# A gated cross-attention block on one core: values for four quads from four buffers, the first norm in place with its statistics on VectorE, and a new order of the work

## The chip, the cores and the metric

The kernel runs on one core of a Trainium2 chip. The metric is the device time of one execution in microseconds (us). The core's engines are TensorE (PE in the profile, its weight loads PEld), VectorE (DVE), ScalarE (ACT), GpSimd (POOL) and SyncE (SP), which here only issues transfers. Each engine works through its own list of instructions in the order written, and waits on semaphores for the others.

## The reference

There are 128 sequences of 128 tokens with 256 features, and as many context tokens.

```python
x = x + tanh(g_xattn) * attention(layernorm(x), ctx, ctx)      # 16 heads of 16, softmax, biases
x = x + tanh(g_ffn) * ffn(layernorm(x))
# ffn: 256 -> 2 x 704 -> 256, h = silu(gate) * up; every linear layer of it takes its
# input and its weights after a quantisation to FP4 and back, in blocks of 16 with one scale
# layernorm: (x - mean) / sqrt(var + 1e-5)
```

## The kernel before

The sequences are worked in 64 groups of two (BATCHES = 2), so a group is 256 tokens. A group goes through the stages one after the other: load, first norm, transposes, query, key and value products, a trip of q and k through memory to get the operands of the scores by head, scores and their row maximum, transposed scores, exponential, values, head normalisation, output product and residual, second norm, quantisation of x, gate and up products, quantisation of h, down product, result, store.

The kernel is a software pipeline. Every engine runs a loop over `it` from 0 to GROUPS + DEPTH, and in one iteration it does each stage for another group: `group(it, behind)` is the group it - behind, or nothing at the two ends. The order of the calls within an iteration is written out by hand for each engine, and so is the number of iterations that a stage stands behind. In the middle 56 iterations every stage has a group; the first eight fill the pipeline and the last eight drain it.

The precision of the products is made up of parts: a float32 operand is split into a high part (ScalarE, `high`, `hidden_high`) and a low part (VectorE, `low_part`, `hidden_low`), and a product is three matmuls for each 128 rows (`product`, L892). Scores use q and k in three bfloat16 parts each: `project` (ScalarE, L545), `split_1`, `split_2` (GpSimd, L443, L447), `second_part` (ScalarE, L550).

The PSUM memory has eight banks: two for the scores (`s_bank`), one for transposed scores (`st_bank`), one for values and the transposed row maximum (`pv_bank`), and four that everything else takes in turn (`ring`). The list RING has the uses of an iteration in their order on TensorE, each with the semaphore that says that its bank has been read; `wait_bank` makes a use wait for the one four places before it.

What the change touches:

- *Values* (`values`, L977). The scores of a sequence come in four quads of four heads. `scores_T` (L959) makes one quad in `st_bank`, `exponential` (L616) writes it to one of PR_BUFS = 3 buffers `pr`, and `values(g, pair)` multiplies two quads at once, 16 matmuls each with 32 columns of `va`. `take_oT` copies `pv_bank` when both pairs of a sequence are there.
- *First norm.* ScalarE makes the sum of x (`sums`, L564) and, after GpSimd's `minus_mean` (L429), the sum of squares (`squares`, L570); GpSimd's `scale_of_squares` (L434, L437, L439) makes scale and shift; ScalarE's `normalise` (L556) writes `xn`, which TensorE transposes (`xn_T`, L914). The second norm does the same with `x1` and `xn2`.
- *Order.* The lists of all five engines, and RING.
- *Transfers* (SyncE). `load_x` waits for the norm of the group two before; `send_q`, `send_k` write the parts of q and k to memory, `load_ops` reads them back by head in nine transfers. `take_mT` on ScalarE (L581) sends the transposed row maximum to three more rows of the scores' operand.

Of the kernel before, what the change touches and what calls it, by code (L numbers as in the profile page):

```python
# [5 lines left out]
P = 128  # L6
# [8 lines left out]
BATCHES = 2  # L15
# [3 lines left out]
DEPTH = 8  # L19
# [10 lines left out]
PR_BUFS = 3  # L30
# [7 lines left out]
def flamingo_block(nc, x, ctx_tokens, g_xattn, g_ffn, w_q, b_q, w_k, b_k, w_v, b_v, w_o, b_o, w_gate, w_up, w_down, out):  # L38
# [14 lines left out]
    with ExitStack() as ctx:  # L53
# [16 lines left out]
        minus_half = sb("minus_half", [P, 2])  # L70
        bq_t = sb("bq_t", [P, KD])
# [16 lines left out]
        sum1 = sb("sum1", [P, BATCHES])  # L88
        squares1 = sb("squares1", [P, BATCHES])
# [10 lines left out]
        xn = sb("xn", [P, BATCHES, D])  # L100
# [116 lines left out]
        def group(it, behind):  # L217
# [5 lines left out]
        RING = [(1, xnT_lo, 1, 1),  # L223
                (6, gu_read, 4, 3),
                (6, gu_act, 8, 6),
                (1, cT_lo, 1, 1),
                (6, gu_read, 4, 4),
                (1, qf_ready, 4, 4),
                (8, o_ready, 1, 1),
                (7, hqT_lo, 4, 1),  # L230
                (7, hqT_lo, 4, 2),
                (4, attn_ready, 2, 1),
                (1, kf_ready, 4, 4),
                (4, attn_ready, 2, 2),
                (5, xqT_lo, 1, 1),
                (1, v_ready, 1, 1),
                (7, hqT_lo, 4, 4),
                (4, aT_lo, 1, 1),
                (5, gu_read, 4, 1),
                (5, gu_act, 8, 2),  # L240
                (4, x1_ready, 1, 1),
                (5, gu_read, 4, 2)]
        XNT, GU3, GU4, CT, GU5, QP, DN, HT0, HT1, OT0, KP, OT1, XQT, VP, HT2, AT, GU0, GU1, OP, GU2 = range(20)
# [60 lines left out]
        def _(sp):  # L304
# [79 lines left out]
            for it in range(ITERS):  # L384
                if (g := group(it, 0)) is not None:
                    load_x(g)
                if (g := group(it, 2)) is not None:
                    send_k(g, 0)
                if (g := group(it, 0)) is not None:
                    load_c(g)  # L390
                if (g := group(it, 2)) is not None:
                    send_k(g, 1)
                if (g := group(it, 2)) is not None:
                    send_q(g, 1)
                if (g := group(it, 2)) is not None:
                    send_q(g, 2)
                if (g := group(it, 2)) is not None:
                    send_k(g, 2)
                if (g := group(it, 2)) is not None:
                    load_ops(g)  # L400
                if (g := group(it, 1)) is not None:
                    send_q(g, 0)
                if (g := group(it, 8)) is not None:
                    store(g)
                if (g := group(it, 4)) is not None:
                    load_residual(g)
# [4 lines left out]
        def _(pool):  # L411
# [6 lines left out]
            nc.gpsimd.memset(minus_half[:], -0.5).then_inc(ident0, 1)  # L418
            nc.gpsimd.memset(mparts[:], 0.0).then_inc(ident0, 1)
# [5 lines left out]
            pool.wait_ge(ident0, 4)  # L425
# [56 lines left out]
            for it in range(ITERS):  # L482
                if (g := group(it, 6)) is not None:
                    product_C(g, 0)
                if (g := group(it, 5)) is not None:
                    block_scale(qx, xq_steps, g)
                if (g := group(it, 0)) is not None:
                    minus_mean(g, sum1, neg, ln1, ln1_scale)
                if (g := group(it, 6)) is not None:
                    product_A(g, 1)  # L490
                if (g := group(it, 6)) is not None:
                    product_C(g, 1)
                if (g := group(it, 3)) is not None:
                    split_max(g, 1)
                if (g := group(it, 1)) is not None:
                    split_1(qf, qparts, q_split, g, qf_ready)
                if (g := group(it, 0)) is not None:
                    scale_of_squares(g, squares1, var_e, neg, rstd, shift, ln1, ln1_scale, xn_ready)
                if (g := group(it, 1)) is not None:
                    split_1(kf, kparts, k_split, g, kf_ready)  # L500
                if (g := group(it, 1)) is not None:
                    split_2(qf, qparts, q_split, g)
                if (g := group(it, 6)) is not None:
                    block_scale(qh, hq_steps, g)
                if (g := group(it, 4)) is not None:
                    add_bias(g)
                if (g := group(it, 1)) is not None:
                    split_2(kf, kparts, k_split, g)
                if (g := group(it, 5)) is not None:
                    product_A(g, 0)  # L510
                if (g := group(it, 4)) is not None:
                    minus_mean(g, sum2, neg2, ln2, ln2_scale)
                if (g := group(it, 2)) is not None:
                    split_max(g, 0)
                if (g := group(it, 4)) is not None:
                    scale_of_squares(g, squares2, var_e2, neg2, rstd2, shift2, ln2, ln2_scale, xn2_ready)

        @block.scalar
        def _(act):
# [53 lines left out]
            def take_oT(g, b):  # L573
                act.wait_ge(pv_ps, 4 * g + 2 * b + 2)
# [37 lines left out]
            def exponential(g, q):  # L612
                n = 8 * g + q
                act.wait_ge(st_ps, n + 1)
                wait_from(act, pv_ps, (n - PR_BUFS) // 2 + 1)
                nc.scalar.activation(pr[:, n % PR_BUFS], st_bank[:].rearrange("p (h t) -> p h t", h=4), ACT.Exp).then_inc(p_ready, 1)  # L616

            def take_v(g):
                act.wait_ge(v_ps, g + 1)
                wait_from(act, pv_ps, 4 * (g - VA_BUFS + 1))  # L620
# [3 lines left out]
            for it in range(ITERS):  # L624
                if (g := group(it, 4)) is not None:
                    exponential(g, 3)
                if (g := group(it, 6)) is not None:
                    gate_up_C(g, 0)
                if (g := group(it, 4)) is not None:
                    exponential(g, 4)  # L630
                if (g := group(it, 5)) is not None:
                    act.wait_ge(x1_ready, g + 1)
                    sums(g, x1[:, g % X1_BUFS], xn2, sum2, ln2, ln2_scale, xqT_ps)
                if (g := group(it, 1)) is not None:
                    high(xnT[0][:], XNT, xnT_ps, g + 1, q_ps, g, xnT_hi)
                if (g := group(it, 6)) is not None:
                    gate_A(g, 1)
                if (g := group(it, 5)) is not None:
                    squares(g, x1[:, g % X1_BUFS], xn2, squares2, neg2, ln2, ln2_scale)
                if (g := group(it, 4)) is not None:  # L640
                    exponential(g, 5)
                if (g := group(it, 4)) is not None:
                    take_oT(g, 0)
                if (g := group(it, 0)) is not None:
                    act.wait_ge(x_loaded[g % 2], 16 * (g // 2) + 16)
                    sums(g, x_in[:, g % 2], xn, sum1, ln1, ln1_scale, xnT_ps)
                if (g := group(it, 6)) is not None:
                    up_A(g, 1)
                if (g := group(it, 1)) is not None:
                    high(cT[0][:], CT, cT_ps, g + 1, v_ps, g, cT_hi)  # L650
                if (g := group(it, 5)) is not None:
                    normalise(xn2, x1[:, g % X1_BUFS], ln2_scale, rstd2, shift2, g, xqT_ps, xn2_ready)
                if (g := group(it, 3)) is not None:
                    take_mT(g, 0)
                if (g := group(it, 6)) is not None:
                    gate_up_C(g, 1)
                if (g := group(it, 4)) is not None:
                    exponential(g, 6)
                if (g := group(it, 1)) is not None:
                    project(QP, qf, qparts, bq_t, 0.25, q_ps, q_split, q_out, qf_ready, g)  # L660
                if (g := group(it, 4)) is not None:
                    exponential(g, 7)
                if (g := group(it, 7)) is not None:
                    hidden_high(g, 0)
                if (g := group(it, 7)) is not None:
                    hidden_high(g, 1)
                if (g := group(it, 0)) is not None:
                    squares(g, x_in[:, g % 2], xn, squares1, neg, ln1, ln1_scale)
                if (g := group(it, 3)) is not None:
                    exponential(g, 0)  # L670
                if (g := group(it, 4)) is not None:
                    take_oT(g, 1)
                if (g := group(it, 1)) is not None:
                    project(KP, kf, kparts, bk_t, 1.0, k_ps, k_split, k_out, kf_ready, g)
                if (g := group(it, 3)) is not None:
                    exponential(g, 1)
                if (g := group(it, 3)) is not None:
                    take_mT(g, 1)
                if (g := group(it, 5)) is not None:
                    high(xqT[0][:], XQT, xqT_ps, g + 1, gu_ps, 6 * g, xqT_hi)  # L680
                if (g := group(it, 1)) is not None:
                    second_part(qf, qparts, q_split, g)
                if (g := group(it, 1)) is not None:
# [482 lines left out]
```

## Time and profile before

| | |
|---|---|
| median of 3 runs | 2017.43 us (2016.87 to 2022.02) |
| the profiled execution | 2021.09 us, its span 2019.3 us |
| TensorE busy | 1888.7 us, 94% of the span |
| VectorE busy | 1787.1 us, 89% |
| ScalarE busy | 1470.7 us, 73% |
| GpSimd busy | 1179.9 us, 58% |
| transfers | 226 MB, 112 GB/s |
| granted clock of TensorE, mean over the span | 0.973 |

The span runs from the first to the last instruction in the profile, and the execution's time is 1.8 us longer. Busy time is the sum of the instructions' durations without overlap; consecutive instructions of an engine overlap a little, and the ends of matmuls are modelled. In the rows below the times are microseconds from the span's start, unless a column says ns; the engine is followed by the line of the kernel, the operation, what it writes and reads with its shape, and how many instructions are merged in the row. In brackets stands the idle time before it and what ended it.

### The profile page before, as it was taken

How to read it: one execution, taken by the hardware profiler on the slowest of the kernel's cores; microseconds unless marked ns; L12 is line 12 of the kernel's file. 1: busy time of each engine (PE TensorE's matmuls, PEld its weight loads, DVE VectorE, ACT ScalarE, POOL GpSimd, SP SyncE). 2: the span in 40 equal slices, each digit the busy share in tenths (PEclk: the TensorE clock that was granted, in tenths of full speed). 3: DMA queues.
4: the chain of work that ended last, by engine and by line, in shares of the span. 5: the costliest groups of instructions: out<-in, count | busy, mean ns of one | idle time of the engine just before them, and what ended most of it. 6: DMA issues, size and time to landing. Idle time of an engine off the chain costs nothing.

```text
span 2019.3 us, 50508 instructions
## 1 busy us (share of the span) xinstructions
PE 1888.7 (94%) x18232; PEld 1632.6 (81%) x18232; DVE 1787.1 (89%) x2606; ACT 1470.7 (73%) x3861; POOL 1179.9 (58%) x1740
## 2 busy tenths in 40 slices
PE   1568999999999999999999999999999999999996
PEld 1457888888888888888888888888888888888876
DVE  6236999999999999999999999999999999999997
ACT  1567877777877777777778777777777787777652
POOL 2235665666566666656666666666566656666551
PEclk6788999999999999999999999999999999999998
DMA  2465555455545555554555455545555554555300
GB/s 87 102 126 117 116 121 121 119 116 118 126 112 121 119 123 115 119 125 116 117 119 126 109 124 119 126 112 118 125 118 115 119 126 112 123 117 115 80 23 22
DMA packets 206471, 226.33 MB, mean 112 GB/s; under 512 B 27280, under 2 KB 193680, under 8 KB 193936
## 3 DMA queue, kind: packets, MB, share of 16 engines
q1 hardware_dynamic: 199696, 221.53, 48.2%
q8 instruction: 147, 2.41, 0.6%
q10 hardware_dynamic: 6528, 1.57, 0.4%
q14 instruction: 100, 0.82, 0.2%
HBM read 154.34 MB, written 67.11 MB: 110 GB/s over the span
## 4 chain that ended last, share of the span: by engine, by line
PE 71%; DVE 22%; DMA 2%; ACT 2%; issue 2%; SPq 1%; POOL 0%; ACTq 0%; DVEq 0%; POOLq 0%
PE ring L892 49%; PE ring L914 6%; PE s_bank L989 4%; PE st_bank L959 4%; DVE hqT L736 4%; PE pv_bank L977 4%; DVE qx_c L726 3%; DVE x L806 2%; DVE xn L732 2%; DVE xn L719 2%; PE ring L1009 2%; PE ring L932 1%; DVE qx_v L722 1%; DMA qs<-mT 1%; DVE qx_v L728 1%
## 5 line engine op out<-in xcount | busy, mean ns | idle before, releaser
L892 PE MATMUL ring<-wguT,xqT 128*128 128x512 f32 (+1 forms) x2304 | 581.2, 388 | 0.7 <-DVE xqT L736 0.7
L892 PEld LDWEIGHTS ring<-wguT,xqT 128*128 128x128 f32 x2304 | 401.3, 190 | 48.3 <-DVE xqT L736 1.9
L616 ACT ACTIVATE pr<-st_bank 128x512 f32<-128x512 f32 x512 | 307.1, 600 | 149.0 <-PE st_bank L959 147.2
L783 DVE TENSOR_REDUCE mneg<-s_bank 128x8 f32<-128x1024 f32 x256 | 310.1, 1211 | 53.0 <-PE s_bank L989 53.0
L429 POOL TENSOR_SCALAR neg<-sum 128x2 f32<-128x2 f32 x128 | 114.8, 897 | 255.1 <-ACT xn L564 250.5
L892 PE MATMUL ring<-wdT,hqT 128*128 128x256 f32 x1920 | 252.2, 284 | 0.0
L892 PEld LDWEIGHTS ring<-wdT,hqT 128*128 128x128 f32 x1920 | 240.2, 190 | 0.0
L959 PE MATMUL st_bank<-qs,ks 99*128 99x128 bf16 x2048 | 204.1, 222 | 17.5 <-DMA qs<-mT 12.2
L467 POOL TENSOR_TENSOR h<-u,yh 128x512 f32<-128x512 f32 x128 | 170.8, 1335 | 46.0 <-issue 41.9
L959 PEld LDWEIGHTS st_bank<-qs,ks 99*128 99x128 bf16 x2048 | 124.9, 99 | 78.0 <-issue 52.9
L989 PE MATMUL s_bank<-ks,qs 96*128 96x128 bf16 x2048 | 159.4, 221 | 10.3 <-DMA ks<-k_scr 8.5
L977 PE MATMUL pv_bank<-pr,va 128*32 128x128 f32 x4096 | 166.3, 280 | 0.5 <-ACT mT L581 0.5
L719 DVE SCALAR_TENSOR_TENSOR h<-h,qh_r 128x1408 f32<-128x1408 f32 x66 | 164.7, 2496 | 0.1
L599 ACT ACTIVATE u<-ring 128x192 f32<-128x192 f32 x128 | 42.4, 331 | 160.9 <-PE ring L892 107.6
L989 PEld LDWEIGHTS s_bank<-ks,qs 96*128 96x128 bf16 x2048 | 129.9, 99 | 30.1 <-issue 17.6
L736 DVE TENSOR_TENSOR hqT<-ring,hqT 128x512 fp32r<-128x512 f32 (+2 forms) x256 | 134.6, 547 | 22.0 <-ACT hqT L610 20.9
L977 PEld LDWEIGHTS pv_bank<-pr,va 128*32 128x32 f32 x4096 | 96.9, 109 | 46.6 <-issue 24.2
L437 POOL TENSOR_TENSOR rstd<-var_e,minus_half 128x2 f32<-128x2 f32 x128 | 116.5, 910 | 19.5 <-POOL var_e L434 0.9
L608 ACT ACTIVATE hqT<-ring 128x512 fp32r<-128x512 f32 (+2 forms) x256 | 110.5, 487 | 21.5 <-PE ring L1009 20.2
L447 POOL TENSOR_TENSOR qparts<-qf,qparts 128x512 bf16<-128x512 f32 x64 | 74.5, 1163 | 88.0 <-ACT qparts L550 88.0
L443 POOL TENSOR_TENSOR kf<-kf,kparts 128x512 f32<-128x512 f32 x64 | 74.4, 1162 | 84.6 <-ACT kf L545 84.6
L713 DVE TENSOR_REDUCE qh_amax<-h 128x88 f32<-128x1408 f32 x66 | 106.2, 1610 | 16.5 <-DMA gf<-in_g_ffn_dram 16.5
(135 smaller groups left out, 4759.3 us busy)
## 6 DMA issues: line engine op xcount, KB each, us to landing
ks<-k_scr SPq DMA_DIRECT2D x384, 128.0 KB, 6.8
q_scr<-qparts SPq DMA_DIRECT2D x384, 64.0 KB
k_scr<-kparts SPq DMA_DIRECT2D x384, 64.0 KB
qs<-q_scr SPq DMA_DIRECT2D x64, 384.0 KB, 4.7
x_in<-in_x_dram SPq DMA_DIRECT2D x64, 256.0 KB, 3.0
c_in<-in_ctx_dram SPq DMA_DIRECT2D x64, 256.0 KB, 2.9
qs<-q_scr SPq DMA_DIRECT2D x64, 256.0 KB, 5.3
x<-in_x_dram SPq DMA_DIRECT2D x64, 256.0 KB, 2.7
```

The costliest lines, as they stand in the source:

```text
L429: nc.gpsimd.tensor_scalar(minus[:], sums[:], -1.0 / D, None, ALU.mult).then_inc(steps, 1)
L437: nc.gpsimd.tensor_tensor(rs[:], var[:], minus_half[:], ALU.pow).then_inc(steps, 1)
L467: nc.gpsimd.tensor_tensor(h[:, g % 2, b, 0:WIDE], u[:, 0:WIDE], yh[:, 0:WIDE], ALU.mult).then_inc(h_ready, 1)
L616: nc.scalar.activation(pr[:, n % PR_BUFS], st_bank[:].rearrange("p (h t) -> p h t", h=4), ACT.Exp).then_inc(p_ready, 1)
L719: ins = dve.scalar_tensor_tensor(out=blocks(buf), in0=blocks(buf), scalar=TIE_DOWN, in1=wide(q["r"][:]), op0=ALU.mult, op1=ALU.mult)
L736: dve.tensor_tensor(lo, psum, hi.bitcast(F32), ALU.subtract).then_inc(done, 1)
L783: dve.tensor_reduce(mneg[:, b, 8 * (i % 2):8 * (i % 2) + 8], s_bank[:].rearrange("p j (h t) -> p (j h) t", t=SEQ), AX.X, ALU.max, negate=T ...
L892: ins = pe.matmul(dst, lhs[a][k], rhs[b][k], start=(first and k == 0 and i == 0), stop=(k == n - 1 and i == 2))
L914: ins = pe.transpose(bank(use)[:, k * TOK + b * SEQ:k * TOK + (b + 1) * SEQ], src[:, b, k * P:(k + 1) * P], ident[:])
L959: ins = pe.matmul(st_bank[:, i * SEQ:(i + 1) * SEQ], ks[0:SCORE_ROWS + MAX_ROWS, e, hd, b * SEQ:(b + 1) * SEQ], qs[0:SCORE_ROWS + MAX_ROWS ...
L977: ins = pe.matmul(pv_bank[32 * i:32 * i + 32, q4 * SEQ:(q4 + 1) * SEQ], va[:, g % VA_BUFS, b, 4 * q4 + i, :], pr[:, (8 * g + q) % PR_BUFS, ...
L989: ins = pe.matmul(s_bank[:, q % 2, i * SEQ:(i + 1) * SEQ], qs[0:SCORE_ROWS, e, hd, b * SEQ:(b + 1) * SEQ], ks[0:SCORE_ROWS, e, hd, b * SEQ ...
```

## The change

1. `values(g, b)` now makes all four quads of sequence b at once, 32 matmuls, and PR_BUFS is 4. `pv_ps` counts sequences instead of pairs.
2. The first norm's statistics are made on VectorE: `bn_stats` and `bn_aggr` for each sequence (`statistics_x`, `aggregate`) take the place of ScalarE's sums and squares. GpSimd's `scale_and_shift` makes scale and shift from mean and variance, in four instructions as before. `normalise` writes back into `x_in`, the transposes read `x_in`, the buffer `xn` is gone, and `load_x` waits for the transposes.
3. The lists of all engines and RING have a new order. The stages stand further behind by one iteration (DEPTH = 9), the first one being loads alone. Both halves of `x_in` and `c_in` are kept as they were. On SyncE the sends of q and k take turns, and the residual's load comes first.

```diff
-DEPTH = 8
+DEPTH = 9
-PR_BUFS = 3
+PR_BUFS = 4
             def load_x(g):
-                wait_from(sp, xn_ready, 2 * (g - 1))
+                wait_from(sp, xnT_ps, g - 1)
+            def scale_and_shift(g, aggregated, steps, mean_var, var, minus, rs, sh, applied):
+                pool.wait_ge(aggregated, 4 * g + 4)
+                nc.gpsimd.tensor_scalar(var[:], mean_var[:, :, 1], LN_EPS, None, ALU.add).then_inc(steps, 1)
+                nc.gpsimd.tensor_tensor(minus[:], mean_var[:, :, 0], minus_one[:], ALU.mult).then_inc(steps, 1)
+                wait_from(pool, applied, 2 * g)
+                pool.wait_ge(steps, 4 * g + 2)
+                nc.gpsimd.tensor_tensor(rs[:], var[:], minus_half[:], ALU.pow).then_inc(steps, 1)
+                pool.wait_ge(steps, 4 * g + 3)
+                nc.gpsimd.tensor_tensor(sh[:], minus[:], rs[:], ALU.mult).then_inc(steps, 1)
             def exponential(g, q):
-                wait_from(act, pv_ps, (n - PR_BUFS) // 2 + 1)
+                wait_from(act, pv_ps, (n - PR_BUFS) // 4 + 1)
+            def statistics(src, st, steps, g):
+                wait_from(dve, steps, 4 * g)
+                for b in range(BATCHES):
+                    dve.bn_stats(st[:, b], src[:, b]).then_inc(steps, 1)
+            def aggregate(st, mean_var, steps, scaled, g):
+                dve.wait_ge(steps, 4 * g + 2)
+                wait_from(dve, scaled, 4 * g)
+                for b in range(BATCHES):
+                    dve.bn_aggr(mean_var[:, b], st[:, b]).then_inc(steps, 1)
-            def values(g, pair):
-                b = pair // 2
-                pe.wait_ge(p_ready, 8 * g + 2 * pair + 2)
+            def values(g, b):
+                pe.wait_ge(p_ready, 8 * g + 4 * b + 4)
-                for q in (2 * pair, 2 * pair + 1):
-                    q4 = q % 4
+                for q4 in range(4):
                     for i in range(4):
                         ins = pe.matmul(pv_bank[32 * i:32 * i + 32, q4 * SEQ:(q4 + 1) * SEQ],
-                                        va[:, g % VA_BUFS, b, 4 * q4 + i, :], pr[:, (8 * g + q) % PR_BUFS, i, :], start=True, stop=True)
+                                        va[:, g % VA_BUFS, b, 4 * q4 + i, :], pr[:, (8 * g + 4 * b + q4) % PR_BUFS, i, :], start=True, stop=True)
```

The new lists, in short: each entry is a call with the number of iterations that it stands behind.

```
TensorE: scores 1 (4), gate_up 2 (7), xn_T (2), gate_up 3 (7), context_T (2), values 0 (5), scores_T 4 (5),
  gate_up 4 (7), scores 2 (4), down 0 (9), scores_T 5 (5), down 1 (9), scores_T 6 (5), max_T 0 (4),
  gate_up 5 (7), hidden_T 0 (8), scores_T 7 (5), queries (2), heads_T 0 (5), values 1 (5), keys (2),
  heads_T 1 (5), xq_T (6), hidden_T 1 (8), scores 3 (4), scores_T 0 (4), hidden_T 2 (8), v_product (2),
  scores_T 1 (4), attn_T (5), gate_up 0 (6), max_T 1 (4), scores 0 (3), scores_T 2 (4), gate_up 1 (6),
  output_product (5), scores_T 3 (4)
VectorE: gate_A 0 (7), residual (6), row_max 1 (4), quantise_h 5 (8), gate_C 0 (7), quantise_h 6 (8),
  statistics_x (1), quantise_h 7 (8), gate_A 1 (7), low xnT (2), quantise_h 8 (8), low cT (2),
  quantise_h 9 (8), quantise_x 0 (6), aggregate (1), row_max 2 (4), quantise_x 2 (6), result (9),
  quantise_x 3 to 7 (6), gate_C 1 (7), quantise_x 8 (6), hidden_low 0 (8), quantise_x 9 (6), heads 0 (5),
  quantise_h 0 (7), heads 1 (5), row_max 3 (4), low xqT (6), hidden_low 1 (8), quantise_h 2 (7),
  hidden_low 2 (8), low aT (5), quantise_h 3 (7), row_max 0 (3), quantise_h 4 (7)
GpSimd: split_max 0 (4), block_scale x (6), product_A 1 (7), product_C 1 (7), scale_and_shift (1),
  split_1 q (2), block_scale h (7), split_1 k (2), split_max 1 (4), split_2 q (2), add_bias (5),
  split_2 k (2), product_A 0 (6), minus_mean 2nd norm (5), product_C 0 (6), scale_of_squares 2nd norm (5)
SyncE: load_residual (5), load_x (0), send_q 0, send_k 0, send_q 1, send_k 1, send_q 2, send_k 2 (2),
  load_c (0), load_ops (2), store (8)
```

## Rows read from the trace of the kernel before

**Rows 1.** Busy time by stretch: length, then PE, PEld, DVE, ACT, POOL, clock, DMA.
```profile
983.58:1012.78 29.20, 28.90 (x285) 25.00 (x285) 27.26 (x41) 22.76 (x61) 18.31 (x27) 1.00 0.54 119
...
1859.91:2019.30 159.39, 136.69 (x1171) 117.29 (x1169) 142.56 (x208) 78.57 (x197) 64.86 (x87) 0.96 0.20 47
```

**Rows 2.** Chain that ended last: first and last of 57 equal pieces (start, length).
```profile
223.54 2.54 PE ring L892 x18
...
1859.91 2.54 PE ring L892 x18
```

**Rows 3.** Timeline of TensorE in one steady iteration: start, length, instruction.
```profile
1015.40 0.61 PE L989 MATMUL s_bank<-ks,qs 96*128 96x128 bf16 x8
1015.84 0.60 PE L914 MATMUL ring<-ident,xn 128*128 128x128 f32 x4
1016.21 1.65 PE L892 MATMUL ring<-wguT,xqT 128*128 128x512 f32 x6
1017.78 0.64 PE L977 MATMUL pv_bank<-pr,va 128*32 128x128 f32 x16
1018.36 0.40 PE L959 MATMUL st_bank<-qs,ks 99*128 99x128 bf16 x4
1018.56 1.65 PE L892 MATMUL ring<-wguT,xqT 128*128 128x512 f32 x6
1020.12 0.63 PE L914 MATMUL ring<-ident,c_in 128*128 128x128 f32 x4
...
1022.15 0.23 PE L949 MATMUL pv_bank<-identb,mparts 128*128 128x128 bf16 x1
...
1030.24 0.39 PE L959 MATMUL st_bank<-qs,ks 99*128 99x128 bf16 x4
1030.56 0.64 PE L977 MATMUL pv_bank<-pr,va 128*32 128x128 f32 x16
1031.13 1.69 PE L892 MATMUL ring<-cT,wkT 128*128 128x256 f32 x12
...
1033.46 0.61 PE L989 MATMUL s_bank<-ks,qs 96*128 96x128 bf16 x8
1034.18 0.66 PE L914 MATMUL ring<-ident,xn 128*128 128x128 f32 x4
1034.97 1.66 PE L892 MATMUL ring<-wvT,cT 128*128 128x256 f32 x12
...
1038.22 1.63 PE L892 MATMUL ring<-wguT,xqT 128*128 128x512 f32 x6
1039.69 0.62 PE L989 MATMUL s_bank<-ks,qs 96*128 96x128 bf16 x8
```

**Rows 4.** Timeline of VectorE in the same iteration.
```profile
1013.48 2.60 DVE L719 SCALAR_TENSOR_TENSOR h<-h,qh_r 128x1408 f32<-128x1408 f32 x1
...
1028.22 0.75 DVE L806 SCALAR_TENSOR_TENSOR x<-ring,tf,x 128x512 f32<-128x512 f32 x1 [1.22 <-PE ring L892]
...
1030.40 1.13 DVE L726 TENSOR_SCALAR qx_c<-qx_c 128x512 bf16<-128x512 bf16 x1
...
1039.14 0.75 DVE L736 TENSOR_TENSOR hqT<-ring,hqT 128x256 fp32r<-128x256 f32 x2 [0.37 <-ACT hqT L610]
```

**Rows 5.** Timeline of GpSimd in the same iteration.
```profile
1013.31 1.29 POOL L467 TENSOR_TENSOR h<-u,yh 128x512 f32<-128x512 f32 x1 [0.66 <-issue]
...
1030.07 1.31 POOL L443 TENSOR_TENSOR qf<-qf,qparts 128x512 f32<-128x512 f32 x1
```

**Rows 6.** Groups by line and shape: count, busy us, mean ns, idle before.
```profile
L713 DVE TENSOR_REDUCE qx_amax<-xn 128x32 f32<-128x512 f32 x64 | 43.2, 675 | 5.2 <-ACT xn L556 5.1
...
L570 ACT ACTIVATE xn<-x_in,neg 128x256 f32<-128x256 f32 x128 | 64.6, 521 | 0.4 <-POOL neg L429 0.4
...
L773 DVE RECIPROCAL rden<-ring 128x16 f32<-128x16 f32 x128 | 31.9, 250 | 2.7 <-PE ring L942 2.7
...
L719 DVE SCALAR_TENSOR_TENSOR x<-x,qh_r 128x1408 f32<-128x1408 f32 x1 | 1.6, 1624 | 0.0
```

More of the change, by code:

```diff
@@ L640, in _ @@
[L640 to L649, printed above, removed]
+                if (g := group(it, 7)) is not None:
+                    gate_up_C(g, 0)
@@ L650, in _ @@
+                if (g := group(it, 6)) is not None:
+                    squares(g, x1[:, g % X1_BUFS], xn2, squares2, neg2, ln2, ln2_scale)
+                if (g := group(it, 7)) is not None:
+                    gate_A(g, 1)
+                if (g := group(it, 2)) is not None:
+                    high(xnT[0][:], XNT, xnT_ps, g + 1, q_ps, g, xnT_hi)
+                if (g := group(it, 2)) is not None:
                     high(cT[0][:], CT, cT_ps, g + 1, v_ps, g, cT_hi)
                 if (g := group(it, 5)) is not None:
+                    exponential(g, 4)
@@ L679, in _ @@
[L679 to L683, printed above, removed]
[L684 to L688 removed]
+                    exponential(g, 0)
@@ new lines, in _ @@
+                if (g := group(it, 5)) is not None:
+                    heads(g, 0)
+                if (g := group(it, 7)) is not None:
+                    quantise_h(g, 0)
+                if (g := group(it, 5)) is not None:
+                    heads(g, 1)
+                if (g := group(it, 4)) is not None:
+                    row_max(g, 3)
+                if (g := group(it, 6)) is not None:
+                    low_part(xqT, XQT, xqT_hi, xqT_lo, g)
+                if (g := group(it, 8)) is not None:
@@ L855, in _ @@
                     hidden_low(g, 1)
+                if (g := group(it, 7)) is not None:
+                    quantise_h(g, 2)
+                if (g := group(it, 8)) is not None:
+                    hidden_low(g, 2)
                 if (g := group(it, 5)) is not None:
-                    quantise_x(g, 8)
-                if (g := group(it, 5)) is not None:
-                    quantise_x(g, 9)
-                if (g := group(it, 4)) is not None:
-                    heads(g, 0)
-                if (g := group(it, 2)) is not None:
-                    row_max(g, 0)
@@ L1085, in _ @@
-                if (g := group(it, 8)) is not None:
-                    down(g, 1, it)
-                if (g := group(it, 4)) is not None:
-                    values(g, 2)
-                if (g := group(it, 4)) is not None:
-                    scores_T(g, 7)
-                if (g := group(it, 7)) is not None:
-                    hidden_T(g, 0, it)
-                if (g := group(it, 7)) is not None:
+                if (g := group(it, 4)) is not None:
+                    scores(g, 1)
+                if (g := group(it, 7)) is not None:
+                    gate_up(g, 2, it)
@@ new lines, in _ @@
+                if (g := group(it, 2)) is not None:
+                    xn_T(g, it)
+                if (g := group(it, 7)) is not None:
+                    gate_up(g, 3, it)
+                if (g := group(it, 2)) is not None:
+                    context_T(g, it)
+                if (g := group(it, 5)) is not None:
+                    values(g, 0)
+                if (g := group(it, 5)) is not None:
+                    scores_T(g, 4)
+                if (g := group(it, 7)) is not None:
+                    gate_up(g, 4, it)
@@ new lines, in _ @@
+                if (g := group(it, 4)) is not None:
+                    scores(g, 2)
+                if (g := group(it, 9)) is not None:
+                    down(g, 0, it)
+                if (g := group(it, 5)) is not None:
+                    scores_T(g, 5)
+                if (g := group(it, 9)) is not None:
+                    down(g, 1, it)
+                if (g := group(it, 5)) is not None:
+                    scores_T(g, 6)
+                if (g := group(it, 4)) is not None:
+                    max_T(g, 0)
@@ new lines, in _ @@
+                if (g := group(it, 7)) is not None:
+                    gate_up(g, 5, it)
+                if (g := group(it, 8)) is not None:
+                    hidden_T(g, 0, it)
+                if (g := group(it, 5)) is not None:
+                    scores_T(g, 7)
+                if (g := group(it, 2)) is not None:
+                    queries(g, it)
+                if (g := group(it, 5)) is not None:
+                    heads_T(g, 0, it)
+                if (g := group(it, 5)) is not None:
+                    values(g, 1)
```

401 lines of the change are left out of this document (182 added, 219 removed).

## The prediction, made before the changed kernel ran

> **What bounds the kernel now.** I read four views, from coarse to fine. The table of stretches comes first: one steady iteration keeps TensorE busy 28.90 of 29.20 us, VectorE 27.26, ScalarE 22.76 and GpSimd 18.31, at the full granted clock, 2.4 GHz [rows 1]. So the first suspect is TensorE, the second, 6% behind, VectorE. The chain of waits gives the period: its piece of 18 matmuls (the products that follow each other across the wrap of the order) starts at 223.54 and last at 1859.91, 56 iterations later, so one iteration takes 1636.4 / 56 = 29.22 us [rows 2]. The rest of the span, some 383 us, is setup, fill and drain; the drain keeps TensorE busy 136.7 of 159.4 us [rows 1].
>
> Busy is not the same as needed, because the matmuls' ends are modelled. I therefore measured TensorE by starts: a block costs the start of the next block less its own start, and the same kind of block beside a different neighbour shows what the neighbour costs [rows 3]. The reader should see two kinds of loss. One is real waiting. A block of eight score matmuls takes 0.44 us before the transposes of xn (1015.40 to 1015.84), but 0.72 before those of xn2 (1033.46 to 1034.18), which wait for the quantised activations: 0.28 lost. Four transposes take 0.37 before a product (1015.84 to 1016.21), but 0.79 before the value product (1034.18 to 1034.97), whose ring bank has to be emptied by the head normalisation: 0.42 lost. Together 0.70 us in each iteration. The other is the change of kind. The block of two quads of values, 16 matmuls of 32 columns, takes 0.58 whatever follows (1017.78 to 1018.36, 1030.56 to 1031.13), and four matmuls ahead of it take 0.32 where they take 0.20 ahead of a product (1030.24, 1018.36).
>
> VectorE waits only twice in an iteration, 1.22 us for the down product and 0.37 for ScalarE [rows 4]. With the usual overlap of 0.08 at the second wait that is 1.67, so its own work fills about 27.55 of 29.22. Of this some is not work. The big scaling of h takes 2.60 us in the iteration [rows 4] and 1.62 in setup, where GpSimd is idle [rows 6]; in the iteration GpSimd's product had started 0.17 us before it and ran to 1014.60 [rows 5]. The small clamp of c takes 1.13 [rows 4], beside a GpSimd subtraction that ends at 1031.38 [rows 5]; a few tenths would be expected. Together about 1.75 us in each iteration is VectorE standing behind GpSimd.
>
> **The change, part by part, for one steady iteration.**
>
> *Values of four quads at once.* 64 matmuls stay 64; four blocks become two. In a block the last of 16 matmuls lasts about 0.28, so 16 starts lie within 0.64 - 0.28 = 0.36, three steps of 0.12 between groups of four [rows 3]. Four more groups in the same block cost 4 x 0.12 = 0.48 against 0.58 for a block of their own, and the entry of 0.12 falls away: 0.22 for each merge, 0.44 for two. Bounds: nothing, if a matmul is all that is paid, and 0.70 if a whole exit (0.58 - 0.36 = 0.22) and more goes. I take 0.44, worked out from the rows nearest.
>
> *The order of TensorE.* The two waits of 0.70 are where xn2 and the heads are consumed too soon after they are made. In the new order heads(g,0) is followed by the values, the key product, transposes, scores, before VP needs its bank, and quantise_x(9) has two PE products of slack by my walk (below). I take the 0.70 as gone. Against that, a product ahead of transposes or values takes 1.56 to 1.57, ahead of scores 1.47 [rows 3]: 0.09 for this change of kind. There are four such places now (xn's values, context, first row maximum, values after the down product) and six in the new order (xn, context, hidden 0, heads 0, heads 1, second row maximum): +0.18. So TensorE's own need goes from 29.22 to 29.22 - 0.44 - 0.70 + 0.18 = 28.26; adding up every block of the new order by such pair costs gave me 28.33, which I keep as its floor.
>
> *First norm.* ScalarE loses the two sums and two squares passes, each with its read of the accumulator; a squares pass alone is 0.52 us [rows 6]. ScalarE has over 6 us idle, so this is worth nothing by itself; what hides it is the idle time ahead of the exponentials. GpSimd keeps four small operations, now in a row behind product_C(g,1), and stays under 19 us of 29. VectorE gains two bn_stats of 256 elements and two bn_aggr of 6 values for each group. No row shows either. Below: four times the smallest operation, 0.25 each less 0.08 overlap, 0.68 [rows 6]. Above: each bn_stats as dear as the 128x512 reduction, 0.68, and 0.25 for each bn_aggr, 1.86 [rows 6]. A 256-element pass is half of that reduction, so I take 0.34 and 0.16, two of each: 1.0 us. These sit on an engine with 1.67 us to spare, and that cover is the point of the forecast: VectorE goes to 27.55 + 1.0 = 28.55 if it stands behind GpSimd as long as now.
>
> *Buffers, depth, transfers.* x_in is normalised in place, so load_x(g) waits for the transposes of group g-2, at the start of the iteration, while the statistics want x only in the next one: about 16 us of slack. What is behind it on SyncE's queue is send_q and send_k; q is ready just after, so nothing there is late. Loading q and k for the scores is issued last, near 28 us, and the scores want them at 24.5 us of the next iteration. The residual's load still waits for the store just ahead of it, as before. The row maximum's transfer has now 8.1 us between its transpose and the scores that use it (1022.15 to 1030.24) without a wait; in the new order I count 8.5 and 8.9. The fourth pr buffer lets exponential 4 start when values(g,0) ends, and it does not have to be earlier. DEPTH 9 adds an iteration of loads and statistics that lies in the fill; from xn's transposes to the down product it is seven iterations in both orders. I cost ramps at -1, within 8 either way.
>
> *The walk of VectorE through the new order.* Against TensorE's starts (0 = scores(g,1)): residual at 0, statistics near 3, first row maximum wait none; down ends at 11.4, result is reached at 11.0 and waits about 0.5; quantise_x(9) ends at 16.2 where xq_T wants it at 18.7; row_max(g,3) is reached at 19.6 but its scores end at 20.1; hidden_low(g,1) ends at 22.6 where gate_up(g,0) wants its bank at 22.8; quantise_h(4) ends at 28 to 29. GpSimd's add_bias (23.9 to 25.2) would now hold quantise_h(3), about 0.7, and its product_C one of the small h steps, 0.4: 1.1 instead of 1.75. So VectorE's need lies between 27.9 and 28.6, and it ends an iteration no more than a few tenths late.
>
> **Sum.** The period is the larger of TensorE's 28.33 and VectorE's 27.9 to 28.6, plus a bit for the thin slack at gate_up: I take 28.6. That saves 0.62 x 56 = 35 us and the ramps 1. Made against the profiled execution, 2021.1 us with a span of 2019.3, this gives 1985; the runs' median is 2017.4, 3.7 below it, so 1982.
>
> The Trainium skill ("SBUF — State Buffer", section Who interferes with whom) says that VectorE and GpSimd share a port pair as an exclusive lock, which a VectorE instruction with two SBUF inputs needs when GpSimd reads SBUF, and whoever comes first holds it for the whole instruction. The 2.60 against 1.62 us agree. By that rule a bn_stats, with one input, is never held, but every quantising step with two inputs can be; what this makes of the time is rival 1.
>
> **Rivals.**
> 1. *VectorE becomes the bound and stands longer behind GpSimd (slower).* Place: quantise_h(3), (9), (7), (8) and quantise_x(3) against product_A, split_1, split_2 and add_bias, 1.2 to 1.3 us each. VectorE without its stands is 27.55 - 1.75 + 1.0 = 26.8. If three of them meet in full, 3.6 us, the period is 30.4; with one partly met, 3.0, it is 29.8 and the time 2017 + 0.6 x 56 = 2051. It decides from 2.4 us of standing. For it: VectorE's free time is spent. Against: my walk finds 1.1.
> 2. *The gain is eaten by statistics (no change).* bn_stats at its upper bound, 1.86, with standing as now: 29.4, that is 2017 + 10 or, with a little less standing, the same as before, 2011 to 2023.
> 3. *TensorE's floor is reached.* VectorE stands under 1.2 us and everything arrives: 28.33, 50 us less, 1967.
> 4. *The merge saves nothing* (a matmul is all that is paid): TensorE's floor is 28.77, gain 0.45 x 56 = 25, 1992.
>
> **How the numbers follow.** Forecast (1973 to 1988) 0.42, rival 3 0.20, rival 4 and VectorE slightly over 28.6 (1988 to 2011) 0.18, rival 2 0.07, rival 1 0.13. About 0.3%, 6 us, is what a measurement of this kernel tells from no change. Faster: 0.42 + 0.20 + 0.18 = 0.80; same 0.07; slower 0.13. The range leaves out rival 1 and the best tail of rival 3: 1960 to 2014.
>
> **What would show it.** A period of 28.6 between equal pieces of the chain; value blocks of 32 matmuls costing 1.06 us and only two of them; no wait of transposes for xn2 or of the value product for its bank; VectorE over 28 us busy of the period, each bn_stats near 0.4 us, and its idle under 1; ScalarE near 20 us. Wrong would make it: bn_stats near 0.7, the scaling of h still at 2.5 with another VectorE operation stretched, or a new TensorE wait on a ring bank (gate_up(g,0) first), or on scores' loads.

## The result and the profile after

The changed kernel takes 1937.26 us (median of 4 runs, 1935.60 to 1939.32) against 2018.88 for the kernel before in the same session: 0.9595 of its time, 95% interval 0.9578 to 0.9612. That is 82 us faster. I had forecast 1982, within 1960 to 2014: the sign was right, but the gain was more than twice the 36 us of my sum.

Busy time in one steady iteration, same columns as [rows 1]:

```profile
980.00:1008.00 28.00, 28.00 (x287) 25.47 (x286) 26.78 (x45) 21.09 (x53) 19.92 (x28) 1.00 0.58 126
```

TensorE is now busy without a gap. VectorE is busy for 26.78 of 28 us; before it was 27.26 of 29.2. The chain of waits has the same kind of equal pieces as [rows 2], 57 iterations from the first to the last of these (the marks `...` here and below stand for lines left out):

```profile
206.60 2.88 PE ring L916 x18
...
1801.33 2.88 PE ring L916 x18
```

The period is (1801.33 - 206.60) / 57 = 27.98 us; it was 29.22, and I had taken 28.6, with 28.33 as the floor. By engine, TensorE holds 90% of the chain, where it had 71%:

```profile
PE 90%; DVE 5%; DMA 2%; ACT 1%; issue 1%; SPq 1%; POOL 0%; ACTq 0%; POOLq 0%; DVEq 0%
```

TensorE's timeline through one iteration, to be read against [rows 3] by starts (what a block costs is the start of the next block less its own):

```profile
994.51 0.60 PE L938 MATMUL ring<-ident,x_in 128*128 128x128 f32 x4
994.86 1.64 PE L916 MATMUL ring<-wguT,xqT 128*128 128x512 f32 x6
996.34 0.60 PE L938 MATMUL ring<-ident,c_in 128*128 128x128 f32 x4
996.87 1.08 PE L999 MATMUL pv_bank<-pr,va 128*32 128x128 f32 x32
997.88 0.40 PE L983 MATMUL st_bank<-qs,ks 99*128 99x128 bf16 x4
998.09 1.64 PE L916 MATMUL ring<-wguT,xqT 128*128 128x512 f32 x6
999.57 0.62 PE L1011 MATMUL s_bank<-ks,qs 96*128 96x128 bf16 x8
1000.00 0.48 PE L956 MATMUL ring<-wdT,hqT 128*128 128x256 f32 x2
...
1011.05 0.60 PE L966 MATMUL ring<-ident,oT 128*128 128x128 f32 x4
1011.49 0.60 PE L938 MATMUL ring<-ident,xn 128*128 128x128 f32 x4
1011.92 0.60 PE L1031 MATMUL ring<-ident,h 128*128 128x128 f32 x4
...
1013.03 0.60 PE L1031 MATMUL ring<-ident,h 128*128 128x128 f32 x4
1013.39 1.68 PE L916 MATMUL ring<-wvT,cT 128*128 128x256 f32 x12
```

A block of four quads costs 1.01 us (996.87 to 997.88) where two blocks cost 2 x 0.58. The transposes of xn2 start when the block ahead of them is through (0.44 after 1011.05), and those ahead of the value product take 0.36: both waits are gone. And the gate product ahead of the context's transposes takes 1.48 (994.86 to 996.34), where it took 1.56.

VectorE in the same iteration, with [rows 4]: the scaling of h 2.05 instead of 2.60, the clamp of c 0.29 instead of 1.13, the new statistics 0.74 for both and 0.23 for both aggregations, and two waits, 0.25 and 0.53:

```profile
989.18 2.05 DVE L724 SCALAR_TENSOR_TENSOR h<-h,qh_r 128x1408 f32<-128x1408 f32 x1
...
996.61 0.74 DVE L759 BATCH_NORM_STATS2 stats<-x_in 128x6 f32<-128x256 f32 x2
...
998.66 0.68 DVE L741 TENSOR_TENSOR xnT<-ring,xnT 128x512 fp32r<-128x512 f32 x1
...
1002.79 0.23 DVE L765 BATCH_NORM_AGGREGATE mv<-stats 128x2 f32<-128x6 f32 x2
...
1004.64 0.75 DVE L826 SCALAR_TENSOR_TENSOR x<-ring,tf,x 128x512 f32<-128x512 f32 x1 [0.25 <-PE ring L916]
...
1006.82 0.29 DVE L731 TENSOR_SCALAR qx_c<-qx_c 128x512 bf16<-128x512 bf16 x1
...
1013.01 1.23 DVE L799 TENSOR_REDUCE mneg<-s_bank 128x8 f32<-128x1024 f32 x1 [0.53 <-PE s_bank L1011]
```

The fill became shorter too. The first down product starts at 234.69 in the trace of before and at 216.62 in the one after. These are the rows of TensorE's timeline for it, the kernel before first:

```profile
234.69 0.40 PE L932 MATMUL ring<-wdT,hqT 128*128 128x256 f32 x2
```

```profile
216.62 0.48 PE L956 MATMUL ring<-wdT,hqT 128*128 128x256 f32 x2
```

So of the 81.8 us between the spans, 18.1 lie ahead of the first down product. Within the fill TensorE stands still for transfers four times before (8.49 for the operands of the scores, then 5.44, 3.75 and 2.99 for the row maximum's) and three times after. The kernel before:

```profile
91.03 1.04 PE L989 MATMUL s_bank<-ks,qs 96*128 96x128 bf16 x8 [8.49 <-DMA ks<-k_scr]
...
107.99 0.61 PE L959 MATMUL st_bank<-qs,ks 99*128 99x128 bf16 x4 [5.44 <-DMA qs<-mT]
...
130.81 0.61 PE L959 MATMUL st_bank<-qs,ks 99*128 99x128 bf16 x4 [3.75 <-DMA qs<-mT]
...
156.38 0.61 PE L959 MATMUL st_bank<-qs,ks 99*128 99x128 bf16 x4 [2.99 <-DMA qs<-mT]
```

The changed kernel:

```profile
89.94 1.03 PE L1011 MATMUL s_bank<-ks,qs 96*128 96x128 bf16 x8 [7.51 <-DMA ks<-k_scr]
...
104.77 0.61 PE L983 MATMUL st_bank<-qs,ks 99*128 99x128 bf16 x4 [4.97 <-DMA qs<-mT]
...
128.11 0.40 PE L983 MATMUL st_bank<-qs,ks 99*128 99x128 bf16 x4 [0.64 <-DMA qs<-mT]
```

That is 20.7 us of standing against 13.1.

The same first matmuls of the down product 56 iterations later, the kernel before first, mark where the drain begins:

```profile
1871.07 0.40 PE L932 MATMUL ring<-wdT,hqT 128*128 128x256 f32 x2
```

```profile
1783.38 0.48 PE L956 MATMUL ring<-wdT,hqT 128*128 128x256 f32 x2
```

So the spans fall into three parts. Up to the first down product it is 234.69 before and 216.62 after, 18.1 less. The 56 iterations from there take 1636.38 and 1566.76, 69.6 less. The rest, to the end of the spans at 2019.28 and 1937.49, takes 148.2 and 154.1, 5.9 more. The first and the last part vary: in the trace of e8 below, the changed kernel once more, they are 213.0 and 151.4, and the middle is 1566.85.

### The profile page after: what moved, and what is told of

Read it like the earlier page. It is cut to its first block, busy times and chain, and to the rows that moved or that the text cites. A ratio compares the mean times of both kernels' runs of the same rounds, so it can differ in the third digit from the quotient of the medians.

```text
span 1937.5 us, 50315 instructions
## 1 busy us (share of the span) xinstructions
PE 1835.5 (95%) x18232; PEld 1662.3 (86%) x18232; DVE 1757.9 (91%) x2862; ACT 1365.1 (70%) x3349; POOL 1265.9 (65%) x1741
## 4 chain that ended last, share of the span: by engine, by line
PE 90%; DVE 5%; DMA 2%; ACT 1%; issue 1%; SPq 1%; POOL 0%; ACTq 0%; POOLq 0%; DVEq 0%
PE ring L916 56%; PE pv_bank L999 6%; PE st_bank L983 6%; PE s_bank L1011 6%; PE ring L938 6%; PE ring L1031 4%; PE ring L966 3%; PE ring L956 2%; DMA qs<-mT 1%; DVE qh_amax L718 1%; DMA ks<-k_scr 0%; DVE h L724 0%; PE pv_bank L973 0%; DVE h L737 0%; DMA gf<-in_g_ffn_dram 0%
## 5 line engine op out<-in xcount | busy, mean ns | idle before, releaser
L916 PE MATMUL ring<-wguT,xqT 128*128 128x512 f32 (+1 forms) x2304 | 587.6, 391 | 0.9 <-DVE hqT L741 0.7
L483 POOL TENSOR_TENSOR h<-u,yh 128x192 f32<-128x192 f32 x128 | 96.9, 757 | 225.9 <-DVE u L783 225.8
L459 POOL TENSOR_TENSOR kparts<-kf,kparts 128x512 bf16<-128x512 f32 x64 | 156.5, 2445 | 2.0 <-ACT kparts L560 2.0
L999 PE MATMUL pv_bank<-pr,va 128*32 128x128 f32 x4096 | 139.8, 278 | 1.5 <-ACT pr L626 1.5
L724 DVE SCALAR_TENSOR_TENSOR h<-h,qh_r 128x1408 f32<-128x1408 f32 x66 | 132.8, 2012 | 0.1
L618 ACT ACTIVATE hqT<-ring 128x512 fp32r<-128x512 f32 (+2 forms) x256 | 120.3, 511 | 11.1 <-PE ring L1031 11.0
L999 PEld LDWEIGHTS pv_bank<-pr,va 128*32 128x32 f32 x4096 | 105.1, 110 | 24.4 <-issue 22.0
L1031 PE MATMUL ring<-ident,h 128*128 128x128 f32 (+1 forms) x768 | 116.0, 275 | 0.6 <-DVE h L737 0.4
L916 PE MATMUL ring<-xnT,wqT 128*128 128x256 f32 x768 | 111.5, 296 | 1.1 <-DVE xnT L741 1.1
L916 PE MATMUL ring<-cT,wkT 128*128 128x256 f32 x768 | 109.3, 292 | 0.0
```

Of the source, the lines that this page charges most:

```text
L459: nc.gpsimd.tensor_tensor(parts[:, 2], full[:], parts[:, 1], ALU.subtract).then_inc(steps, 1)
L724: ins = dve.scalar_tensor_tensor(out=blocks(buf), in0=blocks(buf), scalar=TIE_DOWN, in1=wide(q["r"][:]), op0=ALU.mult, op1=ALU.mult)
L916: ins = pe.matmul(dst, lhs[a][k], rhs[b][k], start=(first and k == 0 and i == 0), stop=(k == n - 1 and i == 2))
L999: ins = pe.matmul(pv_bank[32 * i:32 * i + 32, q4 * SEQ:(q4 + 1) * SEQ], va[:, g % VA_BUFS, b, 4 * q4 + i, :], pr[:, (8 * g + 4 * b + q4) % ...
L1031: ins = pe.transpose(bank(HT_USE[c])[0:w, col:col + SEQ], h[:, g % 2, b, k * P:k * P + w], ident[:])
```

## The experiments

From the two traces I had a first theory: TensorE alone sets the period, VectorE is not near its limit, and the gain is made up of the merged values (four blocks with entries 2.70 us, two with entries 2.20: 0.49), of TensorE's waits in the old order, and of the fill. The waits are 0.33 for xn2 and 0.43 for the value product's bank as means over the iterations (the one in [rows 3] has 0.28 and 0.42), and 0.08 ahead of the context's transposes. The rival was the step of my forecast: VectorE with the statistics is at its limit, and what freed the time is that it stands less behind GpSimd.

The first four ran together, beside 2021.84 us for the kernel before.

**e1, pairs of quads in the new order.**

```diff
-            def values(g, b):
+            def values(g, pair):
+                    values(g, 0)
                     context_T(g, it)
-                    values(g, 0)
+                    values(g, 1)
...
+                    values(g, 2)
                     heads_T(g, 0, it)
-                    values(g, 1)
+                    values(g, 3)
```

> The changed kernel with one part undone: values come in blocks of two quads again (four blocks of 16 matmuls in an iteration, the first ahead of the context's transposes, the third ahead of the heads' transposes), with four buffers and the new order otherwise kept. Theory 1 (TensorE alone sets the period, and every block of values costs its exit and its entry): the changed kernel's trace has two blocks of 1.01 us with entries of 0.09, the one before has four of 0.58 with entries of about 0.10, that is 2.20 against 2.70 us, so the period goes from 27.98 to 28.47 and the time by 0.49 x 64 = 31 us to about 1968. Theory 2 (the gain came from the order, and a matmul is all that the values cost): less than 8 us more, under 1945.

Measured: 1971.86 us, 0.9751 of the kernel before (0.9732 to 0.9769), 32 us above the 1940 that the changed kernel's ratio gives beside this 2021.84. The merge carries 31 to 32 us of the 82 (the two intervals leave some 5 us either way). The period is 28.55; the four blocks cost 0.57 to 0.58 each, as before. A block between two of transposes also makes the following transposes dearer, 0.59 (1010.63 to 1011.22) instead of 0.53, and there are two such places; that is most of why the period rose by 0.57 and not by 0.49:

```profile
1010.06 0.65 PE L1001 MATMUL pv_bank<-pr,va 128*32 128x128 f32 x16
1010.63 0.66 PE L938 MATMUL ring<-ident,c_in 128*128 128x128 f32 x4
1011.22 0.64 PE L1001 MATMUL pv_bank<-pr,va 128*32 128x128 f32 x16
1011.80 0.40 PE L983 MATMUL st_bank<-qs,ks 99*128 99x128 bf16 x4
```

All of the difference lies in the full iterations, 0.57 x 56 = 32 us; the fill did not add to it (214.4 to the first down product, against 216.6).

**e2, the statistics alone in the old order.**

```diff
-                    sums(g, x_in[:, g % 2], xn, sum1, ln1, ln1_scale, xnT_ps)
-                    squares(g, x_in[:, g % 2], xn, squares1, neg, ln1, ln1_scale)
                     row_max(g, 3)
+                    statistics_x(g)
...
                     quantise_x(g, 0)
+                    aggregate(stats, mv, ln1, ln1_scale, g)
-                    normalise(xn, x_in[:, g % 2], ln1_scale, rstd, shift, g, xnT_ps, xn_ready)
+                    normalise(x_in[:, g % 2], x_in[:, g % 2], ln1_scale, rstd, shift, g, xnT_ps, xn_ready)
```

> The kernel before with the statistics of the first norm alone moved to VectorE and the norm in place; order, three buffers and blocks of two quads as before. Theory 1 (VectorE is not the bound in the old order, what matters is that xn2 and the heads are late for TensorE): bn_stats and bn_aggr add 0.83 us to an engine that waits 1.67 us, ahead of the down product's result, so nothing, 2013 to 2025. Rival (my forecast's step, VectorE has no time to give): up to 0.83 x 56 = 46 us more, 2065.

Measured: 2030.38 us, 1.0045 of the kernel before (1.0031 to 1.0058): 9 us slower, nearer to nothing than to the rival's 46. Moving the statistics is by itself a small loss in the old order, not a gain. The trace shows that this is not the price of the statistics alone, since they also shift VectorE against GpSimd:

```profile
996.77 2.62 DVE L737 TENSOR_TENSOR h<-qh_v,qh_s 128x1408 f32<-128x1408 bf16 x1
...
1001.91 0.29 DVE L731 TENSOR_SCALAR qx_c<-qx_c 128x512 bf16<-128x512 bf16 x1
```

The clamp of c is down to 0.29 us, but the multiplication of h by its scale takes 2.62, beside a product of GpSimd (996.63 to 997.91). In the kernel before it took 1.61:

```profile
1024.86 1.61 DVE L732 TENSOR_TENSOR h<-qh_v,qh_s 128x1408 f32<-128x1408 bf16 x1
```

VectorE's wait of 1.22 for the down product is gone, and TensorE's two waits remained, 0.42 us each in the mean.

**e3, the same with the values of four quads.**

```diff
-PR_BUFS = 3
+PR_BUFS = 4
...
-                    values(g, 0)
...
+                    values(g, 0)
                     scores_T(g, 4)
...
-                    values(g, 1)
...
-                    values(g, 2)
...
-                    values(g, 3)
+                    values(g, 1)
```

> The run before this one (old order, statistics on VectorE) with the values of four quads at once and four buffers: values 0 moved ahead of scores_T 4, values 1 where the last pair was. Theory 1 (TensorE's blocks add up): 0.49 x 64 = 31 us less than that run, near 1988. Rival (what TensorE saves is given back in its waits for xn2 and for the bank of the value product, since a loop through VectorE from the down product to xq_T sets the period): under 10 us less, about 2010.

Measured: 2000.74 us, 0.9892 (0.9873 to 0.9912), 30 us less than e2. The merge is worth the same 30 us in the old order as the 32 in the new. TensorE's waits at xn2 and at the value product remained: the block ahead of the transposes takes 0.83 us (994.36 to 995.19), the transposes 0.79.

```profile
994.36 0.61 PE L1011 MATMUL s_bank<-ks,qs 96*128 96x128 bf16 x8
995.19 0.66 PE L938 MATMUL ring<-ident,xn 128*128 128x128 f32 x4 [0.21 <-DVE xn L737]
995.98 1.68 PE L916 MATMUL ring<-wvT,cT 128*128 128x256 f32 x12
```

**e4, the old kernel with one GpSimd operation moved.**

```diff
-                    split_1(qf, qparts, q_split, g, qf_ready)
                     scale_of_squares(g, squares1, var_e, neg, rstd, shift, ln1, ln1_scale, xn_ready)
+                    split_1(qf, qparts, q_split, g, qf_ready)
```

> The kernel before with one move on GpSimd: split_1 of q goes behind scale_of_squares of the first norm, so that the small clamp of c on VectorE (1.13 us beside the subtraction, 0.29 in the changed kernel) finds GpSimd idle. The clamp lies between the down product's result and the xn2 that TensorE waits for. If standing behind GpSimd makes xn2 late: the clamp falls by 0.84 us, TensorE's waits of 0.33 for xn2 and 0.43 for the value product's bank go, up to 0.76 x 60 = 45 us less, 1973. If the place in the order makes it late and not the stand: 2015 to 2020.

Measured: 2004.14 us, 0.9912 (0.9896 to 0.9928): 18 us less, from the order of two GpSimd calls. The clamp of c took 0.29 us, and both of TensorE's waits disappeared: 0.45 from the scores to the transposes of xn2, 0.37 from there to the value product. But another wait grew. The context's transposes, whose bank is the one that VectorE's gate_C (L767) has to read first, now start 1.91 us after the gate product, where 1.48 would do:

```profile
996.13 0.61 PE L989 MATMUL s_bank<-ks,qs 96*128 96x128 bf16 x8
996.58 0.61 PE L914 MATMUL ring<-ident,xn 128*128 128x128 f32 x4
996.95 1.67 PE L892 MATMUL ring<-wvT,cT 128*128 128x256 f32 x12
...
1009.77 1.65 PE L892 MATMUL ring<-wguT,xqT 128*128 128x512 f32 x6
1011.68 0.63 PE L914 MATMUL ring<-ident,c_in 128*128 128x128 f32 x4 [0.27 <-DVE u L767]
```

The period was 28.83. Of the 0.75 us (mean) that TensorE no longer waits for xn2 and the bank, 0.35 is given back at the context's transposes, and 0.39 is what the period lost. So the rival was right in part: in the kernel before, one VectorE operation, held 0.84 us by GpSimd in the stretch between the down product and xq_T, was the cause of both waits. It is not enough by itself that the clamp runs free: in e2 it does, another operation is held for 1.01 us instead, and both waits are there.

The next three ran together, beside 2023.20 us for the kernel before.

**e5 and e6, more work for VectorE in the changed kernel.** e6 has `range(6)` in the added loop. The results of the added instructions are not used.

```diff
+                for n in range(2):
+                    dve.bn_stats(extra[:, n], src[:, n % 2])
                 for b in range(BATCHES):
                     dve.bn_stats(st[:, b], src[:, b]).then_inc(steps, 1)
```

> The changed kernel with the two bn_stats of an iteration made twice (the additional ones into a scratch that nothing reads): about 0.66 us more on VectorE in each iteration. Theory 1 (TensorE sets the period alone; VectorE waits 0.25 + 0.53 us): nothing or nearly, 1935 to 1945. Rival (VectorE is at its limit, as forecast): 0.66 x 57 = 38 us more, 1975.

> The changed kernel with the bn_stats made four times: about 2.0 us more on VectorE in each iteration. By theory 1 VectorE's own work is 27.98 less two waits of 0.25 and 0.53 with their overlaps, about 27.05, and with 2.0 more it is 29.05, above TensorE's 27.98: VectorE becomes the bound, 1.07 x 57 = 61 us more, 1998. If its work has more or less to spare than I read from the trace, or stands longer behind GpSimd in another alignment, the time tells by how much.

Measured: e5 1940.38 us, 0.9590 (0.9565 to 0.9616), the same as the changed kernel's 0.9595, its period 28.03 instead of 27.98. So 0.66 us more on VectorE in each iteration costs 0.05 us of period (some 3 us in all, which the interval does not tell from nothing), and my forecast's step, VectorE at its limit, falls. e6 took 2009.87 us, 0.9935 (0.9909 to 0.9960): 69 us more than e5 beside it, where I expected 61 more than the changed kernel. Its trace shows a cause that I had not named. It is not VectorE's sum alone that decides, but one place (the lines are e6's). The statistics stand ahead of the low part of xn, and the down product's bank is the one that held xn's transposes:

```profile
1005.51 0.62 PE L1014 MATMUL s_bank<-ks,qs 96*128 96x128 bf16 x8
1007.47 0.47 PE L959 MATMUL ring<-wdT,hqT 128*128 128x256 f32 x2 [1.34 <-DVE xnT L742]
```

The same place in e5:

```profile
1000.36 0.62 PE L1014 MATMUL s_bank<-ks,qs 96*128 96x128 bf16 x8
1000.97 0.47 PE L959 MATMUL ring<-wdT,hqT 128*128 128x256 f32 x2
```

In the changed kernel the low part ends at 999.34 and the down product starts at 1000.00, 0.66 us later. The hand-over itself takes 0.14 of that (in e6 the low part ends at 1007.33, the product starts at 1007.47), so 0.52 was free. e5 adds 0.66: the block ahead of the down product costs 0.61 (1000.36 to 1000.97) instead of 0.43, and most of that is made up for at later blocks. e6 adds 1.97, and the same block costs 1.96: the period is 29.25, 1.27 more, and the 56 iterations take 69.5 us more than the changed kernel's. VectorE waits 0.46 in each iteration of e6 all the same, for the scores whose row maximum it takes: that wait stands ahead of the added work and cannot take it up.

**e7, e9: the two down products side by side.**

```diff
+                    scores_T(g, 5)
                     down(g, 0, it)
-                    scores_T(g, 5)
                     down(g, 1, it)
```

> The changed kernel with scores_T 5 moved ahead of the first down product, so that the two down products follow each other. In the trace the first matmul of a float32 product costs about 0.08 us more behind a bfloat16 or transposing block (0.20 to 0.23 to the second) than behind another such product (0.12). One such entry less: 0.085 x 64 = 5 us less, 1932. Rival (the step is only how the record shows it): no change.

Measured: 1932.83 us, 0.9555 (0.9530 to 0.9580). The changed kernel had not been timed beside it, so both were run once more together.

> The changed kernel itself, to be timed on the same chip and in the same rounds as the next run: 0.9595 of the kernel before, about 1940 if that shows its 2022 here.

> The changed kernel with scores_T 5 ahead of the first down product, again, now beside the changed kernel: the period in its trace was 27.925 against 27.978, so 0.053 x 64 = 3.4 us less (0.17%); its total of 0.9555 against 0.9595 of the kernel before, from two chips, says 8 us. If the periods are right, 3 to 4 us less than the run beside it.

Measured: the changed kernel 1935.28 us, 0.9586 (0.9563 to 0.9609); with the down products side by side 1933.67 us, 0.9569 (0.9547 to 0.9591), 1.6 us less, well within the intervals. The traces say more than the times: over 40 iterations, from down product to down product, the period is 27.926 us against 27.979, and each of the two came out the same to 0.001 in its other profile. The block of two matmuls that opens the second down product costs 0.24 (998.87 to 999.11) where the first, behind scores, costs 0.33:

```profile
996.54 0.39 PE L983 MATMUL st_bank<-qs,ks 99*128 99x128 bf16 x4
996.74 0.49 PE L956 MATMUL ring<-wdT,hqT 128*128 128x256 f32 x2
997.07 1.96 PE L916 MATMUL ring<-wdT,hqT 128*128 128x256 f32 x15
998.87 0.40 PE L956 MATMUL ring<-wdT,hqT 128*128 128x256 f32 x2
999.11 1.96 PE L916 MATMUL ring<-wdT,hqT 128*128 128x256 f32 x15
```

The version with the shortest period is this one, by 0.05 us; that its total time is shorter than the changed kernel's is not shown.

## Why the prediction was wrong, step by step

*The decomposition.* With e1 to e3 the change splits into its parts: statistics on VectorE +9 us (e2, in the old order; in the new one they were not taken out), the new order with its fourth buffer and its transfers -58 (e2's 2030 to e1's 1972), the merge -32 (e1 to 1940) or -30 (e2 to e3).

*The merge*, forecast at 0.44 us an iteration, was 0.57 in e1 (with a block between transposes) and 0.56 in e2 against e3 (29.30 to 28.74). Right in mechanism, a little small: the exit of a block was 0.14 to 0.15 us rather than 0.10, and I had no row for transposes behind values.

*The waits of 0.70*, in the mean 0.75, were gone, as forecast.

*The change of kind*, +0.18, is the first step that failed. I read 1.56 us ahead of transposes against 1.47 ahead of scores [rows 3] as a price of the change. The 1.56 ahead of the context's transposes was a wait for a bank: VectorE's gate_C ended at 1019.98, the transposes started at 1020.12. In the changed kernel the same pair costs 1.48. Transposes cost nothing to enter; the values do, 0.09 to 0.10, and so does a float32 product behind a bfloat16 block (e7). I had missed a wait of 0.08 and added 0.18 for places where nothing is paid. TensorE's floor was 27.98, where my sum had 28.26 and my walk 28.33: the 0.26 here, 0.13 of the merge and 0.05 of the waits lead to 27.82, and of the 0.16 that is left 0.05 is the setting apart of the two down products (e7). I have no rows for the rest.

*VectorE's need*, 27.9 to 28.6, is the second and larger one: it made me put the period at 28.6, above even my own floor. The statistics cost 0.83 us (0.66 spaced, and 0.16) instead of 1.0. The stands behind GpSimd were overrated: the scaling of h 0.4 instead of 0.7, and the rest nearly nothing. VectorE's own work is 27.98 less its waits of 0.25 and 0.53 and their overlaps, about 27.05. And e5 shows that 0.66 more costs 0.05. With rival 3, TensorE's floor reached, I had the right mechanism at a chance of 0.20, and its size wrong by the step above.

*The ramps*, -1 and within 8, are the third. The two traces give them as -18.1 for the fill and +5.9 for the drain, 12 us won in all. In the fill the loading of the scores' operands and the row maximum's transfer cost TensorE 13.1 us instead of 20.7, which is 7.6 of the 18.1; the other 10.5 I have not split, nor do I know why the drain became longer. It is the order that shortens the fill: in the six traces of the new order besides the changed kernel's first, the first down product starts between 213.0 and 217.8, in the four of the old order between 234.0 and 238.1.

With the measured sizes it is 1.24 x 56 = 70 for the full iterations and 12 for the ramps; I had 0.62 x 56 + 1 = 36. Rivals 1 and 2 did not come, though the mechanism of rival 1 is real: e4 takes one stand away and wins 18 us, and in e2 another one grows by 1.01 us in each iteration. The Trainium skill ("SBUF — State Buffer", section Who interferes with whom) has the one that comes second wait for the whole of the other's instruction; the clamp at 1.13 us beside the subtraction and 0.29 in e4 agrees. What I got wrong is how many such meetings the new order would have; that hangs on tenths of a microsecond.

The order's 58 us can be split further by the traces of e2 and e1. The fill up to the first down product is 19.6 shorter (233.99 to 214.43), the 56 iterations from there 40.9 (1639.86 to 1598.98), and the drain 1.3 longer. In an iteration of e2 TensorE waits 0.42, 0.42 and 0.06 at the places named; in e1 these waits are gone, and the period is 0.75 shorter. What stays open is how much of these waits comes from stands behind GpSimd and how much from the places in the order: e4 shows up to 18 us for one stand in the old order, and an order with the old positions and none of the stands was not tried.

## What to carry to other kernels

Measure an in-order engine by starts and neighbours, and before calling a difference a price of the neighbour, look whether something that it waits for ended just then: a wait of 0.08 us has no bracket in the timeline. An engine's busy share does not tell how much can be added to it; the slack is at the place where the next engine takes the result over, here 0.52 us on an engine with 0.8 us idle. And fill and drain are to be measured apart from the period: here the one became 18.1 us shorter and the other 5.9 longer, and neither follows from what a full iteration saves.

## What the runs showed of the hardware that I had not expected

bn_stats of 256 float32 values takes 0.41 us and a row of them is spaced 0.33; bn_aggr of 6 values takes 0.15. Values of 32 columns cost 0.11 us for each further group of four matmuls, 1.01 for 32 against 0.58 for 16, and about 0.09 to enter. A float32 product behind a bfloat16 block has a first step of 0.20 us, behind another such product 0.12. And a move of one 1.3 us GpSimd operation behind three shorter ones, with nothing added or removed, was worth 0.9% of the kernel.
